# Last attention, second pass: the mask is added onto the scores in PSUM by VectorE, not by TensorE's products

**Profiler page.** One profiled execution on the slowest core, in us unless ns is written; L12 is line 12 of the kernel. 1 busy time (PEld: TensorE's weight loads), 2 busy tenths in 40 slices (PEclk: granted clock), 3 DMA queues, 4 the chain that ended last, 5 costly groups with the idle time before them and its releaser, 6 DMA issues. The chain is left out here.

```text
span 548.5 us, 8410 instructions
## 1 busy us (share of the span) xinstructions
PE 448.8 (82%) x3116; PEld 289.8 (53%) x3116; DVE 328.8 (60%) x897; ACT 185.9 (34%) x401; POOL 118.7 (22%) x113
## 2 busy tenths in 40 slices
PE   7899759978999498956879799799989998806960
PEld 5455625456778353433546465556655555606960
DVE  4646749974897633547684854867676517533432
ACT  3462000025743122314146567122215553222530
POOL 6100110030444159515400200130002001150005
PEclk8999969979999788995889999989998999666995
DMA  4897000041000021031550000000000000011012
GB/s 152 328 452 307 1 1 1 0 149 44 1 0 1 1 63 54 22 97 39 218 256 1 1 1 1 2 1 0 2 0 1 1 0 2 1 38 39 1 40 77
DMA packets 11960, 32.87 MB, mean 60 GB/s; under 512 B 976, under 2 KB 9296, under 8 KB 11024
## 3 DMA queue, kind: packets, MB, share of 16 engines
q1 hardware_dynamic: 10896, 30.23, 14.6%
q0 software_dynamic: 1024, 2.10, 1.3%
HBM read 28.13 MB, written 4.19 MB: 59 GB/s over the span
## 5 line engine op out<-in xcount | busy, mean ns | idle before, releaser
L1053 DVE RECIPROCAL work<-ps 128x256 f32<-128x256 f32 x16 | 28.1, 1755 | 43.3 <-PE ps L996 43.3
L878 POOL TENSOR_TENSOR small<-small,consts 128x4 f32<-128x4 f32 (+2 forms) x15 | 14.9, 991 | 172.2 <-DVE small L850 131.5
L136 PE MATMUL ps<-idle 128*128 128x256 bf16 x265 | 45.1, 316 | 5.6 <-DVE x L565 4.5
L1046 DVE TENSOR_REDUCE tops<-ps 128x16 f32<-128x1024 f32 (+1 forms) x32 | 38.9, 1224 | 14.1 <-PE ps L960 13.6
L1098 ACT ACTIVATE work<-ps 128x1024 f32<-128x1024 f32 x32 | 32.1, 1023 | 27.4 <-PE ps L982 27.3
L1553 DVE SCALAR_TENSOR_TENSOR x<-ps,work,x 128x128 f32<-128x128 f32 x128 | 33.6, 341 | 7.0 <-PE ps L1529 6.8
L136 PEld LDWEIGHTS ps<-idle 128*128 128x128 bf16 x265 | 30.1, 117 | 13.7 <-DVE x L565 7.2
L1529 PE MATMUL ps<-wmoe,xnT 128*128 128x512 f32 x64 | 30.3, 629 | 1.4 <-PEq L1488 1.4
L2489 DVE TENSOR_TENSOR work<-ps,work 128x512 f32<-128x512 f32 x22 | 15.2, 691 | 22.5 <-ACT work L2480 22.5
L2480 ACT ACTIVATE work<-ps 128x512 f32<-128x512 f32 x22 | 13.1, 597 | 41.4 <-PE ps L2458 41.4
L1090 ACT ACTIVATE wmoe<-ps 32x128 f32<-32x128 f32 x64 | 17.1, 268 | 24.1 <-PE ps L969 23.6
(11 more groups left out here) (395 smaller groups left out, 983.3 us busy)
## 6 DMA issues: line engine op xcount, KB each, us to landing
wmoe<-moe_in SPq DMA_DIRECT2D x1, 10752.0 KB, 36.8
wmoe<-moe_in SPq DMA_DIRECT2D x1, 4128.0 KB, 18.0
l1a<-l1a_in SPq DMA_DIRECT2D x1, 2113.5 KB, 11.4
wmoe<-l2f_in SPq DMA_DIRECT2D x1, 1945.0 KB, 7.5
wmoe<-moe_in SPq DMA_DIRECT2D x1, 1536.0 KB, 7.4
wmoe<-l0f_in SPq DMA_DIRECT2D x1, 1232.0 KB, 5.2
windows_in<-zero SPq DMA_DIRECT2D x1, 1024.0 KB, 9.9
consts<-consts_in SPq DMA_DIRECT2D x1, 626.5 KB, 4.8
```

Source lines behind the costliest of these rows:

```text
L136: pe.matmul(k.ps[:, bank, col:col + 256], k.idle[:, 0:P], k.idle[:, 0:256], start=True, stop=True)
L1046: dve.tensor_reduce(tops[:, t, :, 0:a.per], k.ps[:, 2 * (t % 2):2 * (t % 2) + 2, :].rearrange("p n (g m s) -> p (n g) m s", g=2, m=a.per), ...
L1053: dve.reciprocal(a.inv[:, b % 2, :], k.ps[:, 5, 0:S]).then_inc(inverted.handle, 1)
```

**Old kernel.**

| what | value |
|---|---|
| time, median of 3 runs | 550.36 us |
| time of the profiled execution | 550.64 us |
| its span | 548.5 us |
| TensorE, VectorE, ScalarE busy in the span | 448.8, 328.8, 185.9 us |
| the same in 440 to 450 us, second pass | 10.00, 2.18, 5.37 us |
| the same in 450 to 460 us, second pass | 10.00, 3.83, 3.95 us |
| granted TensorE clock in 440 to 460 us | 1.00 |

**Reference program.**

```python
q = (layernorm(x) @ Wq.T).reshape(4, 256, 16, 8)
k, v = split(ctx @ Wkv.T)                            # 4, 64, 16, 8 each
scores = einsum('bqha,bkha->bqkh', q, k) + mask[None, :, :, None]
attn = softmax(scores / sqrt(128), axis=2)
out = einsum('bqkh,bkha->bqha', attn, v).reshape(4, 256, 128)
x = x + out @ Wout.T
```

**Patch.** In the second pass of the last attention TensorE no longer makes the mask products; the scores of a half start their banks afresh. VectorE adds the float32 mask by key, repeated four times, onto the 128 x 1024 scores in place in PSUM, one operation for each half of each batch, and the exponential waits for that. VectorE's order is: both halves of batch 0, then ahead of the reciprocal of batch b both halves of batch b+1. The first pass and the other attentions stay as they are.

```diff
+    masked = k.sig("st_masked")
...
-                for m, (by_key, ident) in enumerate(mask):
+                for m, (by_key, ident) in enumerate(mask if late is None else ()):
                     for n in range(2):
                         pe.matmul(k.ps[:, 2 * x + n, :].rearrange("p (i n) -> p i n", i=2), ident[:, 0:P],
                                   by_key(b, 0, S)[:, None, :].to_broadcast([P, 2, S]), start=m == 0, stop=False,
...
-                                        a.rows(a.queries, g)[:, b * S:(b + 1) * S], start=not mask, stop=True,
+                                        a.rows(a.queries, g)[:, b * S:(b + 1) * S], start=not mask or late is not None, stop=True,
...
+            def add_mask(b):
+                for x in range(2):
+                    st = k.ps[:, 2 * x:2 * x + 2, :].rearrange("p n (i s) -> p (n i) s", i=2)
+                    wait(dve, made, 2 * b + x + 1)
+                    dve.tensor_tensor(st, st, late[:, None, :].to_broadcast([P, 4, S]), ALU.add).then_inc(masked.handle, 1)
+
+            if late is not None:
+                add_mask(0)
             for b in range(B + 1):
+                if late is not None and b + 1 < B:
+                    add_mask(b + 1)
                 if b < B:
                     wait(dve, summed, b + 1)
...
             def exps(b, x):
-                wait(act, made, 2 * b + x + 1)
+                wait(act, made if late is None else masked, 2 * b + x + 1)
...
-        attend(k, a, Queries(k, a, c["a3wq"], None), D ** -0.5, c["a3wo"], k.x, mask3, keys=keys,
+        attend(k, a, Queries(k, a, c["a3wq"], None), D ** -0.5, c["a3wo"], k.x, mask3, keys=keys, late=k.maskT3,
                after=TurnAfter(k, k.x, LN, xs, LN_LN))
```

More of the change, by code:

```diff
@@ L920, in count, with attend @@
             sig.done += n
-def attend(k, a, q, scale, wo, dst, mask=(), row=None, load=None, keys=None, after=None):
+def attend(k, a, q, scale, wo, dst, mask=(), row=None, load=None, keys=None, after=None, late=None):
     scored, topped, turned, tkept, made, expd, summed, weighed, inverted, normed, out_made, added, based = (
@@ L933, in attend @@
                            "recipd", "o_done", "wo_made", "wo_added", "row_based"))
+    masked = k.sig("st_masked")
     counts = {scored: TILES, topped: TILES, turned: TILES, tkept: TILES, made: 2 * B, expd: 2 * B, summed: B, weighed: B,
-              inverted: B, normed: B, out_made: B, added: B, based: 1 if row is not None else 0}
+              inverted: B, normed: B, out_made: B, added: B, based: 1 if row is not None else 0,
+              masked: 2 * B if late is not None else 0}
     base = {s: s.done for s in counts}
```

**Outcome.** Faster: a run takes 0.67% less time than it did.

The kernel after took 543.97 us (median of 20 runs, 540.79 to 550.01). Beside it the kernel before took 546.64 us (median of 20 runs, 544.87 to 550.51; the three runs quoted ahead of the prediction are among them). The ratio is 0.9933, with a 95% interval from 0.9903 to 0.9962: faster by 0.67%, or 3.7 us (2.1 to 5.3 us). It is taken from the means of the runs, 547.75 and 544.06 us, and leaves out the one slow run of the kernel after, at 550.01 us; the medians lie 2.7 us apart. The profiled execution took 544.34 us, its span is 542.2 us.

A forecast was written before the change was run, and what follows sets the result against it. VectorE was to become the limit of the pass: 1.2 us saved before the first reciprocal and 14.0 in place of 15.94 us after it, together 3.1, less waits 2.9 us, giving 547.5 us, range 546.3 to 549.3.

The forecast's parts named there:

- the limit moves to VectorE: Second pass of the last attention: TensorE loses some 8 us of products, VectorE gains eight additions of 1.24 us and becomes the limit.
- 1.2 us ahead of the first reciprocal: Before the first reciprocal, two mask groups on TensorE (2.0 us) give way to about one addition; it starts some 1.2 us earlier.
- 1.94 behind it: From the first to the fourth reciprocal, VectorE's own work and four additions make 14.0 us in place of 15.94.
- a few tenths for waits: Taken off the summed saving of 3.1 us for waits between dependent steps, leaving 2.9 us.
- four additions in a row at full length, 5.0 us: Between the first and fourth reciprocal, VectorE's four additions at 1.24 us each add 5.0 us to its own work.
- the 9.0 assumed: VectorE's own work from first to fourth reciprocal: reciprocal and product (1756 + 421 ns), then rounds of about 3.3 and 3.54 us.
- The strongest way to the other side: An addition reading and writing PSUM takes 2.2 us, not 1.24; five in sequence cost 4.8 us more; slower given 0.06.
- what follows the pass moves along with it: Stages behind the second pass are serial and simply move along with its end.

**Why the prediction was right about the pass and wrong about the time.**

**The main cause.** The kernel became 0.67% faster (ratio 0.9933, interval 0.9903 to 0.9962) because TensorE, which worked without a gap from the first scores of the second pass of the last attention to its third reciprocal, was rid of 32 mask products there, about 1.0 us for every four, while VectorE had waited for it and could take eight additions instead. The stretch from the last maximum of the first pass to the fourth reciprocal of the second shrank from 25.40 to 21.45 us, 3.95 us, in both traces of either kernel. With TensorE's products kept beside VectorE's additions it took 25.94 us, and the time was 1.001 of before (0.9976 to 1.0044): it is the removal that pays, and while TensorE sets the pace the additions cost next to nothing.

**Right: the limit moves to VectorE.** The prediction took VectorE for the limit after the change and made the time from the first to the fourth reciprocal a sum of VectorE's own work. The trace after shows no idle time of VectorE there, and the four reciprocals, which had waited 15.1 us in all for TensorE, wait for nothing. With each addition made twice the time from the first to the third reciprocal grew from 9.82 to 14.89 us, 5.07 us for four further additions. With the mask left out on both engines the time from the first to the fourth was 11.76 us, and TensorE was waited for again: its own work is not far below VectorE's, so the four additions of 1.2 us cost only 1.59 us there. The last of the three rounds has no addition and was VectorE's own before as after, 3.54 and 3.53 us.

**The saving in the pass, forecast at 2.9 us and measured at 3.95.** The prediction added 1.2 us ahead of the first reciprocal and 1.94 behind it, and took off a few tenths for waits. Measured were 1.36 and 2.59 us.

The 1.2 us came near by luck. Two groups of mask products (2.0 us) for one addition (1.24 us) make 0.8 us and not 1.2, and that isn't what happened either. The first exponential didn't move (2.67 us behind the start of the last maximum before and after), and TensorE, rid of four groups there, waited 1.17 and 0.81 us for exponentials of batch 0 before it could make the scores of batch 1. Only the end of one addition stands ahead of the reciprocal, and it costs 0.1 us; so it reads in the timeline of the kernel after, where L984 are the scores, L998 the sum of the probabilities ahead of the reciprocal, L1110 the exponential and L1056 the addition:

```profile
441.43 1.14 PE L984 MATMUL ps<-wmoe 64*128 64x256 f32 x8 [1.17 <-ACT work L1110]
...
443.37 1.13 PE L984 MATMUL ps<-wmoe 64*128 64x256 f32 x8 [0.81 <-ACT work L1110]
...
444.44 1.07 PE L998 MATMUL ps<-work,consts 128*32 128x256 f32 x16
444.55 1.23 DVE L1056 TENSOR_TENSOR ps<-ps,wmoe 128x1024 f32<-128x1024 f32 x1 [0.72 <-PE ps L984]
```

Behind the first reciprocal the estimate of 1.24 us for one addition was right: the row says 1226 ns, read and written in PSUM. The Trainium skill, "VectorE: DVE Perf Modes", section on the TRN2 errata, gives (N + 151) / 0.96 ns for a float32 tensor_tensor add; an estimate by that page for N = 1024 is 1224 ns, and this trace agrees, although here the scores are read from PSUM and written back to it. Wrong was to charge four additions in a row at full length, 5.0 us, and waits besides: two independent additions start 1.14 us apart (at 452.36 and 453.50 us in the timeline of the kernel in which each addition is made twice; a dependent one starts 1.26 us behind), and in the kernel after a pair holds up the next reciprocal by 2.27 and 2.25 us, 4.52 us in all. That is 0.5 us. VectorE's other work in the three rounds came to 13.35 - 4.52 = 8.83 us in place of the 9.0 assumed, and the waits of some 0.2 us were not there.

**The strongest way to the other side** was an addition of 2.2 us, were it to read and write PSUM at that price, and a time of 552.3 us. It took 1.23 us, so that way was closed.

**Wrong: the time itself, by its base.** The prediction subtracted its saving from 550.36 us, the median of three runs within 0.44 us of each other, and said 547.5 us, range 546.3 to 549.3. Over 20 runs the unchanged kernel before has a median of 546.64 us, from 544.87 to 550.51. Its time goes with the mean granted clock of TensorE: among 19 other runs of it, the seven at a clock of 0.915 to 0.918 took 544.8 to 546.8 us, the four at 0.900 took 550.2 to 550.9 us, and those between took 545.8 to 550.4 us. The three runs of the start were all at the upper end. The base was 3.7 us too high, more than the predicted saving of 2.9 us; the saving taken from 546.64 us would have given 543.7 us, beside 543.97 us measured. That it comes so near is in part luck: the medians lie 2.7 us apart and the means 3.7, and the pass gave 3.95 us where 2.9 had been forecast. As a ratio the forecast was 0.5% faster, and 0.67% was measured. The Trainium skill, "TensorE: Matmul & The Clock Gate", section "What's actually happening", says that when the clock rises is "run-variable" for one kernel. The two traces of the unchanged kernel before agree: in 50 to 100 us its mean granted clock was 0.90 in one and 0.93 in the other, and the last maximum came at 437.52 and at 436.58 us.

**Left out: the clock behind the pass.** The prediction said that what follows the pass moves along with it. The traces of before and after differ by 6.3 us, and 2.5 us of it lie behind the pass: 9.47 against 8.94 us up to the routing products, and 9.03 against 7.09 us from there to the first scatter. The 16 routing products took 3.56 us at a granted clock of 0.50 before and 1.92 us at the full clock after. It was so in both traces of each. TensorE's new gaps are not needed for it: with them filled by idle products (TensorE busy for 9.45 to 9.86 of every 10 us) the products still took 1.92 us. It goes with the pass as TensorE leaves it, since the three traces with mask products on TensorE have 3.55 to 3.56 us and the five without have 1.92 us, but by what step is not settled. Nor is it shown that it belongs to every run: the two traces of before took 550.64 and 549.56 us, at the upper end of its spread, and no run at 545 us was traced. Nor does it stay in the whole time: the second traces of before and after differ by only 3.9 us (547.5 and 543.6 us), since stages ahead of the last maximum and behind the first scatter, the same in both kernels, took 1.1 and 1.3 us longer in the second trace of after. The difference of the 20 runs, 3.7 us (2.1 to 5.3), holds the 3.95 us of the pass, and the 6.3 us of the first two traces lie outside it. And where seven runs of before and four of after were made side by side, before took 544.9 to 545.9 us and after 541.1 to 541.2 us at a mean clock of 0.908 and above, and 549.5 to 550.4 and 545.6 to 545.9 us at 0.903 and below: about 4 us in either group. The 20 runs of the kernel after don't part so cleanly: at a mean clock of 0.908 they took 541.9 to 545.6 us. So the pass is what the change is worth; a part of the 2.5 us in the mean can't be excluded.

**What to carry to other kernels.**

Where one engine works without a gap and another waits for it, as here, work moved over is nearly free until the receiver's row is full: add up the receiver's row for each round, with independent operations at the distance of their starts (1.14 us here) rather than at their length (1.23 us). Read the gain from the stage, mark to mark, where two traces of one kernel agree within 0.01 us, and not from the difference of two spans. Ask how far the unchanged kernel's time spreads over many runs before an absolute time is given: here three runs agreed within 0.1%, and the kernel's runs spread over 1%, with the mean granted clock.

**What the runs showed of the hardware.**

An addition that reads and writes the same 128 x 1024 float32 scores in PSUM takes 1226 ns, no more than a maximum that only reads them (1224 ns in the same trace). The same 16 float32 matrix products of the routing took 3.56 us at a granted clock of 0.50 and 1.92 us at 1.00. Two of the eight traces had a dip of the clock inside the pass. In the kernel with each addition made twice it was granted at 0.50 in 443 to 445 us, behind a wait of TensorE of 2.35 us, and again in 463 to 469 us, from the middle of a wait of 5.02 us. The other was the kernel without any mask, here by stretch (columns: length, busy time and instructions of PE, PEld, DVE, ACT and POOL, granted clock, DMA share, GB/s):

```profile
438.00:440.00 2.00, 1.13 (x8) 0.76 (x8) 0.00 (x0) 1.94 (x6) 0.00 (x0) 1.00 0.00 0
440.00:442.00 2.00, 1.71 (x8) 1.18 (x8) 0.00 (x0) 1.16 (x2) 0.00 (x0) 0.52 0.00 0
442.00:443.00 1.00, 1.00 (x10) 0.40 (x12) 0.00 (x0) 0.58 (x1) 0.00 (x0) 0.50 0.00 0
```

Its first reciprocal came 1.4 us later behind the last maximum than in the kernel after, though this kernel had less to do: in the dip the score products of one half took 2.08 us in place of 1.13, and the sums of the probabilities 1.63 us in place of 1.07. TensorE had waited 1.17 and 0.81 us just before, and in the kernel after it waited as long in the same places and kept the full clock.
